# Lower heads' maxima of a biased attention: from a subtraction on VectorE to the bias of ScalarE's exponentials

### What is the reference?

```python
scores = einsum('bhqd,bhkd->bhqk', q, k) + rel_bias[None]      # (16, 16, 128, 128)
scores = where(mask, NEG, scores)
p = softmax(scores, axis=-1)
out = einsum('bhqk,bhkd->bhqd', p, v)
```

### What does the change do?

The biased attention no longer subtracts the lower heads' maxima on VectorE. VectorE negates the eight maxima into a new small tile, and ScalarE makes eight exponentials, one per head, with the negated maximum as bias. The two other attentions keep the subtraction and the one exponential.

```diff
         mx, less, rsum = sb("mx", [128, 2, NH]), sb("less", [128, 2, NH // 2]), sb("rsum", [128, S])
+        less_lo = sb("less_lo", [128, 2, NH // 2])
...
                 def exp_lo(b):
                     act.wait_ge(centred.sem, centred.at(0, b))
-                    act.activation(P[:, b % 2, 0:NH // 2, :], P[:, b % 2, 0:NH // 2, :], ACT.Exp,
-                                   scale=scale).then_inc(exped_lo.sem, 1)
+                    if where is None:
+                        last = act.activation(P[:, b % 2, 0:NH // 2, :], P[:, b % 2, 0:NH // 2, :], ACT.Exp, scale=scale)
+                    else:
+                        for j in range(NH // 2):
+                            last = act.activation(P[:, b % 2, j, :], P[:, b % 2, j, :], ACT.Exp,
+                                                  bias=less_lo[:, b % 2, j:j + 1], scale=scale)
+                    last.then_inc(exped_lo.sem, 1)
...
                     dve.tensor_reduce(mx[:, par, 0:NH // 2], s3, AX.X, ALU.max)
                     dve.drain()
-                    dve.tensor_tensor(low, s3, mx[:, par, 0:NH // 2].unsqueeze(2).to_broadcast([128, NH // 2, S]),
-                                      ALU.subtract).then_inc(centred.sem, 1)
+                    if where is not None:
+                        ins = dve.tensor_scalar(less_lo[:, par, :], mx[:, par, 0:NH // 2], -scale, None, ALU.mult)
+                    else:
+                        ins = dve.tensor_tensor(low, s3, mx[:, par, 0:NH // 2].unsqueeze(2).to_broadcast([128, NH // 2, S]),
+                                                ALU.subtract)
+                    ins.then_inc(centred.sem, 1)
```

### Where does the old version spend its time?

How to read it: one execution, slowest core, us unless ns; L and a number is a source line. 1 busy time by engine, 2 the same in 40 slices (tenths; PEclk the granted TensorE clock), 3 DMA queues, 4 the chain that set the end, 5 groups by cost and what they waited for, 6 DMA issues and landing times. The chain is left out here.

```text
span 1952.9 us, 34426 instructions
## 1 busy us (share of the span) xinstructions
PE 1501.4 (77%) x13171; PEld 1084.3 (56%) x13171; DVE 1209.1 (62%) x2842; ACT 790.1 (40%) x1794; POOL 420.4 (22%) x467
## 2 busy tenths in 40 slices
PE   4798568699798999996999988999999798300016
PEld 2566444456555777775788864666666466200014
DVE  2797736589687355554666646644443588787663
ACT  2685314366532555552565544522222387000003
POOL 1451015432101144443322220000000232100022
PEclk9998669789899899997999998999999899655558
DMA  2000000100101000000300000000000000122100
GB/s 80 2 3 3 8 21 1 34 2 2 66 1 44 1 1 2 2 2 1 131 2 1 2 20 1 1 1 1 0 1 1 24 3 8 44 38 32 35 8 22
DMA packets 29638, 31.72 MB, mean 16 GB/s; under 512 B 5585, under 2 KB 24867, under 8 KB 28835
## 3 DMA queue, kind: packets, MB, share of 16 engines
q1 hardware_dynamic: 29475, 29.53, 5.4%
HBM read 25.32 MB, written 4.19 MB: 15 GB/s over the span
## 5 line engine op out<-in xcount | busy, mean ns | idle before, releaser
L1889 DVE TENSOR_TENSOR sub_hid<-sub_act_g,psum 128x512 f32<-128x512 f32 x160 | 109.5, 685 | 173.0 <-ACT sub_act_g L1864 172.0
L1864 ACT ACTIVATE sub_act_g<-psum 128x512 f32<-128x512 f32 x160 | 95.0, 597 | 294.2 <-PE psum L1824 294.1
L1834 PEld LDWEIGHTS psum<-sub_experts_d,sub_hid 128*128 128x128 f32 x1280 | 165.4, 191 | 76.9 <-issue 61.7
L1834 PE MATMUL psum<-sub_experts_d,sub_hid 128*128 128x128 f32 x1280 | 170.6, 277 | 6.8 <-DVE sub_hid L1889 6.6
L253 POOL TENSOR_SCALAR all_X<-all_X,sub_norm_st 128x128 f32<-128x128 f32 x44 | 37.1, 852 | 623.1 <-DVE sub_norm_st L237 591.8
L1823 PE MATMUL psum<-all_XT,sub_experts_g 128*128 128x512 f32 x320 | 168.3, 608 | 2.0 <-DVE sub_hid L1889 2.0
L1824 PE MATMUL psum<-all_XT,sub_experts_u 128*128 128x512 f32 x320 | 166.3, 602 | 0.0
L2458 PE MATMUL psum<-all_ident,sub_count 16*128 16x16 f32 x1 | 0.3, 285 | 209.6 <-DVEq L2539 209.6
L281 ACT ACTIVATE sub_norm_st<-sub_norm_st,all_eps 128x16 f32<-128x16 f32 x11 | 3.4, 307 | 302.0 <-DVE sub_norm_st L235 302.0
L2458 PEld LDWEIGHTS psum<-all_ident,sub_count 16*128 16x128 f32 x1 | 0.2, 178 | 210.4 <-DVEq L2539 210.4
L592 ACT ACTIVATE sub_P<-psum,sub_less 128x128 f32<-128x128 f32 x384 | 104.4, 388 | 25.3 <-DVE sub_less L654 25.3
(11 more groups left out here) (483 smaller groups left out, 3594.3 us busy)
## 6 DMA issues: line engine op xcount, KB each, us to landing
sub_experts_g<-in_f_g SPq DMA_DIRECT2D x1, 2048.0 KB
sub_experts_u<-in_f_u SPq DMA_DIRECT2D x1, 2048.0 KB
sub_experts_d<-in_f_d SPq DMA_DIRECT2D x1, 2048.0 KB
dist_scratch<-sub_dist SPq DMA_DIRECT2D x4, 256.0 KB, 2.9
sub_dist_rows<-dist_scratch SPq DMA_DIRECT2D x8, 128.0 KB, 3.5
costs_scratch<-sub_cost_rows SPq DMA_DIRECT2D x8, 128.0 KB, 3.0
sub_here<-costs_scratch SPq DMA_DIRECT2D x8, 128.0 KB, 3.9
sub_gates<-gate_scratch SPq DMA_DIRECT2D x8, 128.0 KB, 2.6
```

Of the source, the lines that this page charges most:

```text
L1834: last = mm(m.PS[:, 4 + e % 2, j * 128:(j + 1) * 128], hid[:, e % 2, c, j * 128:(j + 1) * 128], wd[:, chunks * e + c, :], start=(c == 0), ...
L1864: act.activation(act_g[:, n % 2, :], m.PS[:, 2 * (n % 2), :], ACT.Silu).then_inc(silued.sem, 1)
L1889: dve.tensor_tensor(hid[:, e % 2, u % chunks, :], act_g[:, n % 2, :], m.PS[:, 2 * (n % 2) + 1, :], ALU.mult).then_inc(freed.sem, 1)
```

### How fast was the old version?

| what | before |
| --- | --- |
| time, median of 3 runs | 1956.74 us (1952.32 to 1956.89) |
| time of the profiled execution | 1954.7 us |
| its span | 1952.9 us |
| TensorE matmul busy | 1501.4 us (77%) |
| VectorE busy | 1209.1 us (62%) |
| ScalarE busy | 790.1 us (40%) |
| GpSimd busy | 420.4 us (22%) |
| VectorE's additions of the position bias, one per round | 388.7 to 505.6 us after the start |

### Did it help?

The edit hardly moved the run time (-0.38%).

With the change the kernel took 1949.37 us (median of 7 runs, 1945.84 to 1950.21), against 1956.06 us for the kernel before (median of 7 runs, 1952.32 to 1959.3). The ratio is 0.9962, with a 95% interval from 0.9948 to 0.9976: 0.24 to 0.52% faster. The profiled execution's own time is 1945.84 us, its span 1944.0 us. It is the fastest of the seven, so the 8.9 us between the two spans say a little too much. The medians' ratio is 0.38% faster; as the interval reaches down to 0.24%, these runs do not settle on which side of the forecast's line of 0.3% the change lies.

A forecast was written before the change was run, and what follows sets the result against it. VectorE was taken to bound the biased attention's rounds, then TensorE at 7.1 to 7.25 us. Saving about 0.6 us in each of 16 rounds, 9.6 us, gave 1947 us, range 1942 to 1954 us.

The forecast's parts named there:

- the forecast's line of 0.3%: Whole kernel: chances of 0.76 for faster by over 0.3%, 0.19 for within 0.3%, 0.05 for slower.
- VectorE sets the pace: Second layer's biased attention: VectorE is busy 7.27 us of each 7.79 us round and, with drains, practically never idle.
- The subtraction costs 1.92 us a round: Biased attention, VectorE: removing the subtraction over 128x1024 takes 1.92 us off each round.
- The multiply costs 0.17 us, and VectorE's round falls to 6.05 us: Biased attention, VectorE: the added 128x8 multiply costs 0.17 us, as an existing one; VectorE's round falls to about 6.05 us.
- TensorE then becomes the limit, at 7.1 to 7.25 us: Biased attention: with VectorE relieved, TensorE bounds the round, which comes down to 7.1 to 7.25 us.
- Both of TensorE's waits for other engines: Each round, 0.34 us before the scores and 0.39 us before the output product; both should nearly vanish.
- 0.6 us in each of 16 rounds, 9.6 us: Biased attention's sixteen rounds: each saves about 0.6 us, 9.6 us together, and nothing behind the stage takes it back.
- ScalarE's longer round fits, with 0.3 us to spare: Biased attention: eight exponentials raise ScalarE's round by 1.1 us to about 6.4 us, some 0.3 us before the next copy.
- The feared way to a slower end: Eight exponentials at full 0.39 us latency hold up TensorE's copies: rounds about 8.2 us, 1963 us; slower had chance 0.05.

### Why was the prediction right in the time, and where its steps were off?

The main cause of the gain: in nine of the sixteen rounds VectorE, which set the pace, stood still for about 0.78 us inside its subtraction, behind a GpSimd pass over the keys that in eight of the nine had started 0.12 to 0.13 us earlier. The change removes the subtraction and that wait with it. In the kernel before, with the subtraction kept and only GpSimd's two passes put in another order, the subtraction took 1.22 us where it had taken 2.00 and those rounds fell from 7.76 to 6.99 us; with the change they take 6.90 us. So without the collision only 0.09 us a round would have been left to gain. As a whole the kernel with the other order took 1953.23 us, a ratio of 0.9974 [0.9962, 0.9985], which overlaps the change's. The subtraction's work was never removed with the wait left in. By an estimate from these rows that alone would also have been enough: 7.76 - 1.22 + 0.17 = 6.71 us of VectorE's time a round, less than the 6.90 us at which something else takes over.

- "VectorE sets the pace": right for those nine rounds. With a VectorE pass of the same shape put back into the changed kernel, behind the signal that frees the exponentials, the rounds went back to 7.83 us and the time to 1957.77 us, beside 1957.65 us for the kernel before. The gain lay in VectorE's time, and not in the lower exponentials' earlier start, for that kernel kept most of it (1.14 us after the scores, against 0.81 us with the change and 2.19 us before). Of the time put back, 0.58 us were again a wait for GpSimd, in the multiply.
- "The subtraction costs 1.92 us a round": a mean over two things, 1.22 us of work and, in most rounds, 0.78 us of waiting. The forecast took it all for work. As both went together, the sum did not suffer.
- "The multiply costs 0.17 us, and VectorE's round falls to 6.05 us": the multiply took 0.37 us, since it too starts while a GpSimd pass runs (438.54 us, in a pass from 437.61 to 438.88 us) and ends 0.03 us behind it. VectorE's round without its wait is 6.90 - 0.68 = 6.22 us.
- "TensorE then becomes the limit, at 7.1 to 7.25 us": off in size, and only a part of what holds the round. Both of TensorE's waits for other engines did vanish, as forecast, but the round is 6.90 us. TensorE's 7.1 us busy was no floor: over one long round it showed 7.03 us before and 6.77 us after, with the same products. Where the output product need not wait, it begins 0.17 us before the transposes ahead of it end, and takes 0.39 us in place of 0.49. And TensorE alone does not hold the round: with half of the lower transposes left out it had 0.44 us less, and the round still took 6.91 us. A chain through two engines holds it: from the scores' start to the upper transposes 2.60 us, to their copy on ScalarE 1.07 us, to the upper exponentials 0.91 us, through these 2.18 us, and 0.14 us to the next scores, in all 6.90 us. The forecast did not add up this chain. TensorE's own sequence with the change also comes to 6.90 us (6.77 us busy and 0.14 us before the scores), so its bound was near; whether it would hold the round with a shorter chain was not tried.
- "0.6 us in each of 16 rounds, 9.6 us": two errors that nearly cancel, and so partly luck. Nine rounds gave 0.86 us or more; the first two, at mean granted clocks of 0.73 and 0.74 in both kernels, nothing; the rest 0 to 0.29 us. Between the first and the last upper maxima 117.73 us became 109.02 us, 8.7 us. From there to the next sublayer's first expert weights 26.69 us became 25.67 us, and behind that nothing was taken back (1422.06 and 1421.74 us). The medians of the whole kernel differ by 6.7 us, and the ratio's interval allows 4.7 to 10.2 us. The time came out at 1949.37 us, where 1947 us was forecast, inside the range.
- "ScalarE's longer round fits, with 0.3 us to spare": right. Eight exponentials took 2.45 us together, where the forecast took 2.17 us from eight that read PSUM, and ScalarE still stood idle for 0.42 us before the next copy. With one exponential in their place the round was 6.91 us and the kernel took 1950.12 us, so they held nothing up. The feared way to a slower end, in which each took its full 0.39 us in turn, did not come: each shows 0.39 us, but they overlap.

### What carries over to other kernels?

Before taking a duration as the price of an instruction, look at its spread over the rounds and at what GpSimd does when it starts: one VectorE pass that takes 1.22 us in some rounds and 2.00 in others of equal clock is partly a wait, and an order that starts GpSimd's pass elsewhere may give most of what moving the work would give. When an engine that sets the pace is relieved, the next limit may be a closed chain through several engines, as long as the busiest one's own work or longer, so that less work on the busiest one gains nothing; add up the chain's members from one round's timeline before trusting busy time.

### What did the runs show of the hardware that was not expected?

VectorE's subtraction and GpSimd's pass, both with two inputs in SBUF, did not share: whichever began first kept its 1.22 or 1.03 us, and the other took 2.00 or 2.11 us; a start 0.02 us ahead or 0.12 us behind made the difference. The kernel before slipped from the short to the long rounds after its fifth and stayed there for nine, until GpSimd had no key pass left. What made it slip was not tried.

A multiply of only 128x8 elements took 0.17 us alone, 0.37 us when it met the end of a GpSimd pass, and 0.95 us when it began 0.12 us into one. In both cases it ended 0.03 us behind the pass (438.91 and 438.88 us; 436.45 and 436.42 us).

Eight exponentials over 128x128 took 2.45 us from SBUF and 2.18 us from PSUM.
